# Adding the query bias on VectorE instead of on TensorE, in a fused cross-attention and FFN kernel

## What was changed

The bias matmuls, the padded bias matrix, the row of ones and their preparation are gone. The bias comes in with one value per output feature, `bq_rows[p, j]`, by a DMA on ScalarE's queue, and is scaled once. VectorE adds it as it takes the bank out of PSUM into float32 in SBUF (`q_sum`), which frees the bank; ScalarE rounds that to the high part, and GpSimd subtracts for the low part.

```diff
 # TensorE, project_query
-                if not second:
-                    pe.matmul(dst, bq_hl[:, (4 * h + e) * P:(4 * h + e + 1) * P], ones_row[:, :], start=True, stop=False)
                 for n in range(4 * second, 4 * second + 4):
                     for p, (w, t) in enumerate(((high[WQ], xt_h), (low[WQ], xt_h), (high[WQ], xt_l))):
-                        m = pe.matmul(dst, w[:, KT * h + n, e * P:(e + 1) * P], t[:, n, :], start=False, stop=(n == KT - 1 and p == 2))
+                        m = pe.matmul(dst, w[:, KT * h + n, e * P:(e + 1) * P], t[:, n, :], start=(n == 0 and p == 0),
+                                      stop=(n == KT - 1 and p == 2))
...
 # VectorE, query_weight
-                dve.wait_ge(bq_hi, 2)
-                last = slice(QROWS - 1, QROWS)
-                dve.scalar_tensor_tensor(bq_hl[last, :], bq_copies[last, :], apply[last, WQ:WQ + 1], bq_high[last, :], ALU.mult,
-                                         ALU.subtract).then_inc(bq_ready, 1)
+                dve.tensor_scalar(bq_scaled[:, :], bq_rows[:, :], apply[:, WQ:WQ + 1], None, ALU.mult).then_inc(bq_ready, 1)
...
 # VectorE, query(i, on, h)
-                groups = slice(4 * h, 4 * h + 4)
-                dve.wait_ge(q_hi, 2 * on["a"] + h + 1)
-                dve.tensor_tensor(qf_l[:, groups, :], lin[b][:, :].rearrange("p (g t) -> p g t", g=4), qf_h[:, groups, :],
-                                  ALU.subtract).then_inc(lin_free[b], 1)
+                dve.wait_ge(q_lo, positive(2 * on["a"] + h - 1))
+                dve.wait_ge(lin_ready[b], use + 1)
+                dve.tensor_tensor(q_sum[h].rearrange("p (g t) -> p g t", g=4), lin[b][:, :].rearrange("p (g t) -> p g t", g=4),
+                                  bq_scaled[:, 4 * h:4 * h + 4].unsqueeze(2).broadcast_to([P, 4, P]), ALU.add).then_inc(lin_free[b], 1)
...
 # ScalarE
+            act.dma_start(bq_rows[:, :], bq.rearrange("(j p) -> p j", p=P), allow_slow_non_contiguous=True).then_inc(bq_rows_loaded, 16)
 # ScalarE, query_weight
-                act.activation(bq_high, bq_copies, ACT.Copy, scale=apply[0:QROWS, WQ:WQ + 1]).then_inc(bq_hi, 1)
-                act.activation(bq_hl[0:1, :], bq_copies[0:1, :], ACT.Copy, scale=apply[0:1, WQ:WQ + 1]).then_inc(bq_hi, 1)
 # ScalarE, query_high(i, on, h)
-                b, use = lin_at(i, f"Q{h}")
-                act.wait_ge(lin_ready[b], use + 1)
+                act.wait_ge(*emptied(i, f"Q{h}"))
...
-                act.activation(qf_h[:, 4 * h:4 * h + 4, :], lin[b][:, :].rearrange("p (g t) -> p g t", g=4), ACT.Copy).then_inc(q_hi, 1)
+                act.activation(qf_h[:, 4 * h:4 * h + 4, :], q_sum[h].rearrange("p (g t) -> p g t", g=4), ACT.Copy).then_inc(q_hi, 1)
...
 # GpSimd
+            def query_low(on, h):
+                pool.wait_ge(q_hi, 2 * on["a"] + h + 1)
+                pool.tensor_tensor(qf_l[:, 4 * h:4 * h + 4, :], q_sum[h].rearrange("p (g t) -> p g t", g=4), qf_h[:, 4 * h:4 * h + 4, :],
+                                   ALU.subtract).then_inc(q_lo, 1)
...
+                query_low(on, 0)
                 probs_low(on, 3)
...
+                query_low(on, 1)
                 probs_low(on, 4)
```

More of the change, by code:

```diff
@@ L63 @@
 HIGH_FIRST = ("X0", "X1", "z")
-QROWS = 33
 LATE = 2
@@ L134, in xattn_ffn_kernel @@
         wr_hl = sb("wr_hl", [P, KT, 2 * EXPERTS], F16)
-        bq_hl = sb("bq_hl", [P, D], F16)
-        ones_row = sb("ones_row", [P, P], F16)
         bo_all = sb("bo_all", [P, D])
@@ L145, in xattn_ffn_kernel @@
         amax, amax_all = ({n: sb(f"{name}{n}", [P, PAIRS[n] + (n == WQ)]) for n in PAIRS} for name in ("amax", "amax_all"))
-        bq_rows = sb("bq_rows", [P, D // P])
+        bq_rows, bq_scaled = (sb(n, [P, D // P]) for n in ("bq_rows", "bq_scaled"))
         bq_amax, peak = sb("bq_amax", [P, 1]), sb("peak", [P, 5])
@@ L161, in xattn_ffn_kernel @@
         qt = sb("qt", [STACK, GROUP, KV_HEADS, P], F16)
-        bq_copies = qt[0:QROWS, :, :, :].rearrange("p j g t -> p (j g t)")[:, 0:2 * D].bitcast(F32)
-        bq_high = qt[0:QROWS, :, :, :].rearrange("p j g t -> p (j g t)")[:, 2 * D:3 * D]
+        q_sum = [sb("q_sum", [P, HALF]), wkv_raw[:, 7, :]]
         kv = sb("kv", [P, 2, KV])
@@ L217, in xattn_ffn_kernel @@
         w_loaded = {(n, c): sem(f"w_loaded{n}_{c}") for n in PAIRS for c in range((PAIRS[n] + 1) // 2)}
-        wkv_loaded, bq_rows_loaded, bq_loaded, bkv_loaded, bo_loaded, keys_loaded = (
-            sem(f"{name}_loaded") for name in ("wkv", "bq_rows", "bq", "bkv", "bo", "keys"))
+        wkv_loaded, bq_rows_loaded, bkv_loaded, bo_loaded, keys_loaded = (
+            sem(f"{name}_loaded") for name in ("wkv", "bq_rows", "bkv", "bo", "keys"))
         w_max, w_hi, w_lo = ({n: sem(f"w_{name}{n}") for n in PAIRS} for name in ("max", "hi", "lo"))
@@ L224, in xattn_ffn_kernel @@
         kv_w_hi, kv_w_lo = sem("kv_w_hi"), [sem(f"kv_w_lo{n}") for n in range(2)]
-        bq_max, bq_ready, bq_zero, bq_hi = sem("bq_max"), sem("bq_ready"), sem("bq_zero"), sem("bq_hi")
+        bq_max, bq_ready = sem("bq_max"), sem("bq_ready")
         const_ready = sem("const_ready")
@@ L239, in xattn_ffn_kernel @@
         ctx_hi, ctx_split = sem("ctx_hi"), sem("ctx_split")
-        q_hi = sem("q_hi")
+        q_hi, q_lo = sem("q_hi"), sem("q_lo")
         kv_maxed, kv_spreaded = sem("kv_maxed"), sem("kv_spreaded")
@@ L369, in _ @@
             sp.dma_start(ctx_raw[:, :, :], ctx_t[0]).then_inc(ctx_loaded, 16)
-            sp.dma_start(bq_rows[:, :], bq.rearrange("(p j) -> p j", p=P)).then_inc(bq_rows_loaded, 16)
             load_weight(WQ, wq)
             def key_value_weights():
-                sp.dma_start(bq_copies, bq.partition_broadcast(QROWS)).then_inc(bq_loaded, 16)
                 sp.dma_start(wkv_raw[:, :, :], wkv).then_inc(wkv_loaded, 16)
@@ L414, in stack_queries @@
                 if slot == 1:
-                    j = i if h == 0 else i - 1
-                    sp.wait_ge(*emptied(j, f"Q{h}"))
+                    tile = on["a"] if h == 0 else on["b"]
+                    sp.wait_ge(q_lo, 2 * tile + h + 1)
                     sp.sem_inc(sync_at, 1)
@@ L541, in linear_step @@
                     if at(i, 0):
-                        if step == 0:
-                            pe.wait_ge(bq_ready, 1)
                         pe.wait_ge(w_lo[WQ], KT * unit + (4 if k == 0 else 8))
@@ L647, in _ @@
             pe.wait_ge(ident_done, 2)
-            pe.wait_ge(ones_done, 3)
+            pe.wait_ge(ones_done, 2)
             def tail_iteration(i):
@@ L840, in query @@
                 b, use = lin_at(i, f"Q{h}")
-                groups = slice(4 * h, 4 * h + 4)
-                dve.wait_ge(q_hi, 2 * on["a"] + h + 1)
-                dve.tensor_tensor(qf_l[:, groups, :], lin[b][:, :].rearrange("p (g t) -> p g t", g=4), qf_h[:, groups, :],
-                                  ALU.subtract).then_inc(lin_free[b], 1)
+                if at(i, 0):
+                    dve.wait_ge(*((bq_ready, 1), (kv_w_lo[1], 2))[h])
+                dve.wait_ge(q_lo, positive(2 * on["a"] + h - 1))
+                dve.wait_ge(lin_ready[b], use + 1)
+                dve.tensor_tensor(q_sum[h].rearrange("p (g t) -> p g t", g=4), lin[b][:, :].rearrange("p (g t) -> p g t", g=4),
+                                  bq_scaled[:, 4 * h:4 * h + 4].unsqueeze(2).broadcast_to([P, 4, P]), ALU.add).then_inc(lin_free[b], 1)
             def keys_values(i, on):
@@ L1106, in query_weight @@
                 act.wait_ge(w_apply[WQ], 1)
-                act.wait_ge(bq_loaded, 16)
-                act.wait_ge(bq_zero, 1)
-                act.activation(bq_high, bq_copies, ACT.Copy, scale=apply[0:QROWS, WQ:WQ + 1]).then_inc(bq_hi, 1)
-                act.activation(bq_hl[0:1, :], bq_copies[0:1, :], ACT.Copy, scale=apply[0:1, WQ:WQ + 1]).then_inc(bq_hi, 1)
                 for block in range(BLOCKS[WQ]):
@@ L1168, in value_high @@
                 act.wait_ge(pv_ready, 8 * on["b"])
-                act.wait_ge(ones_done, 3)
+                act.wait_ge(ones_done, 2)
                 act.activation(v_h, kv[:, 1, :].rearrange("p (h d) -> p h d", h=KV_HEADS), ACT.Copy,
@@ L1299, in _ @@
             pool.memset(ones16[:, :], 1.0).then_inc(ones_done, 1)
-            pool.memset(ones_row[:, :], 1.0).then_inc(ones_done, 1)
-            pool.memset(bq_hl[:, :], 0.0).then_inc(bq_zero, 1)
             def weight_max_all(n):
@@ L1349, in probs_low @@
                 pool.tensor_tensor(p_l[par], probs[:, par, :], p_h[par], ALU.subtract).then_inc(p_lo, 1)
+            def query_low(on, h):
+                if "a" not in on:
+                    return
+                pool.wait_ge(q_hi, 2 * on["a"] + h + 1)
+                pool.tensor_tensor(qf_l[:, 4 * h:4 * h + 4, :], q_sum[h].rearrange("p (g t) -> p g t", g=4), qf_h[:, 4 * h:4 * h + 4, :],
+                                   ALU.subtract).then_inc(q_lo, 1)
             def iteration(i):
```

## What the kernel has to compute

```python
Q = layernorm(x) @ Wq + bq            # 32 heads of 32
K = ctx @ Wk + bk                     # 8 heads of 32
V = ctx @ Wv + bv
w = softmax(Q @ K.T / sqrt(32))
x = x + (w @ V) @ Wo + bo
z = layernorm(x) @ A_w.T              # 64 experts x rank 8
z = z * softmax(top_16(layernorm(x) @ Wq_w.T @ keys.T))
x = x + z @ B_w.T * 2.0
```

## The kernel as it stood

| | before |
|---|---|
| time, median of 3 runs | 1651.11 us (1649.21 to 1652.97) |
| profiled execution | 1647.67 us, span 1645.9 us |
| TensorE matmul busy | 1474.1 us (90%) |
| VectorE busy | 1160.1 us (70%) |
| ScalarE busy | 845.1 us (51%) |
| GpSimd busy | 599.0 us (36%) |
| TensorE busy from 800 to 1000 us | 195.83 of 200 us, granted clock 1.00 |
| period of one iteration in the steady part | 45.8 us |
| start of the first matmul | 29.97 us |

### Profiler output for the unedited kernel

One profiled execution on the slowest core, in us unless ns is written; L12 is line 12 of the kernel. 1 busy time (PEld: TensorE's weight loads), 2 busy tenths in 40 slices (PEclk: granted clock), 3 DMA queues, 4 the chain that ended last, 5 costly groups with the idle time before them and its releaser, 6 DMA issues.

```text
span 1645.9 us, 44311 instructions
## 1 busy us (share of the span) xinstructions
PE 1474.1 (90%) x15800; PEld 1033.3 (63%) x15800; DVE 1160.1 (70%) x2424; ACT 845.1 (51%) x1736; POOL 599.0 (36%) x548
## 2 busy tenths in 40 slices
PE   2734589999999999999999999999999999999877
PEld 2624366676666677676666777667666667766533
DVE  6465457777777777777777777777777787777553
ACT  4154655555555555555555555555555555555430
POOL 2222643334333334434333333433433343443220
PEclk9767799999999999999999999999999999999899
DMA  9432455556555555555655555555655555555340
GB/s 362 138 75 57 81 105 126 137 128 147 136 125 124 130 134 123 133 130 137 143 127 129 134 126 136 118 135 126 146 137 131 123 137 129 130 123 116 91 94 26
DMA packets 463364, 209.25 MB, mean 127 GB/s; under 512 B 420283, under 2 KB 444987, under 8 KB 461660
## 3 DMA queue, kind: packets, MB, share of 16 engines
q1 hardware_dynamic: 463324, 208.72, 53.5%
HBM read 66.01 MB, written 16.78 MB: 50 GB/s over the span
## 4 chain that ended last, share of the span: by engine, by line
issue 25%; PE 24%; DVE 17%; POOL 10%; ACT 10%; DMA 7%; SPq 4%; POOLq 1%; ACTq 0%; DVEq 0%
PE lin L516 16%; DMA pt<-wkv_raw 6%; ACT wkv_raw L1162 6%; POOL wkv_raw L1349 4%; SPq L447 4%; POOL ctx_l L1389 4%; PE lin L531 4%; DVE score_max L807 3%; DVE exp_bias L812 3%; DVE b_space L835 2%; PE turn L498 2%; DVE k_stack L859 2%; ACT wkv_raw L1150 2%; DVE kv L852 1%; DVE kv_max L854 1%
## 5 line engine op out<-in xcount | busy, mean ns | idle before, releaser
L1162 ACT ACTIVATE wkv_raw<-scores,exp_bias,exp_scale 128x128 f32<-128x128 f32 x1024 | 384.7, 457 | 439.7 <-DVE exp_bias L812 438.9
L1349 POOL TENSOR_TENSOR wkv_raw<-wkv_raw 128x512 f16<-128x512 f32 x256 | 298.1, 1165 | 703.3 <-ACT wkv_raw L1150 696.3
L531 PE MATMUL lin<-xt_h,wq_space 128*128 128x128 f16 x4096 | 381.5, 221 | 0.9 <-DVE wq_space L712 0.9
L531 PE MATMUL lin<-xt_l,wq_space 128*128 128x128 f16 x2048 | 367.9, 221 | 0.0
L516 PE MATMUL lin<-wo_space,wkv_raw 128*128 128x512 f16 x1536 | 365.5, 381 | 1.3 <-DMA wkv_raw<-b_space 1.3
L531 PEld LDWEIGHTS lin<-xt_h,wq_space 128*128 128x128 f16 x4096 | 320.4, 99 | 1.8 <-DVE wq_space L712 1.2
L812 DVE TENSOR_SCALAR exp_bias<-score_max,exp_scale 128x4 f32<-128x4 f32 x256 | 203.7, 796 | 46.9 <-POOL exp_scale L1337 18.6
L516 PEld LDWEIGHTS lin<-wo_space,wkv_raw 128*128 128x128 f16 x1536 | 142.0, 98 | 148.3 <-issue 3.7
L531 PEld LDWEIGHTS lin<-xt_l,wq_space 128*128 128x128 f16 x2048 | 203.0, 99 | 0.0
L516 PE MATMUL lin<-b_space 128*128 128x512 f16 x768 | 187.9, 385 | 1.4 <-DVE b_space L797 1.4
L807 DVE TENSOR_REDUCE score_max<-scores 128x4 f32<-128x512 f32 x256 | 174.8, 683 | 18.2 <-PE scores L611 15.1
(11 more groups left out here) (134 smaller groups left out, 2458.4 us busy)
## 6 DMA issues: line engine op xcount, KB each, us to landing
x_in<-x SPq DMA_DIRECT2D x32, 512.0 KB, 3.8
ctx_raw<-ctx_t SPq DMA_DIRECT2D x32, 512.0 KB, 3.9
qt<-qf_h SPq DMA_DIRECT2D x512, 32.0 KB, 1.9
wq_space<-x SPq DMA_DIRECT2D x31, 512.0 KB, 3.5
out<-wo_space SPq DMA_DIRECT2D x31, 512.0 KB, 2.9
qt<-qf_l SPq DMA_DIRECT2D x256, 32.0 KB, 2.4
wq_space<-wq SPq DMA_DIRECT2D x4, 1024.0 KB, 10.1
wo_space<-wo SPq DMA_DIRECT2D x4, 1024.0 KB, 9.5
```

The lines of the kernel that those rows point to most:

```text
L531: m = pe.matmul(dst, w[:, KT * h + n, e * P:(e + 1) * P], t[:, n, :], start=False, stop=(n == KT - 1 and p == 2))
L1162: e = act.activation(probs[:, g % 2, head], scores[g % 2][:, head], ACT.Exp, bias=exp_bias[:, g % 2, j:j + 1], scale=exp_scale[:, 0:1])
L1349: pool.tensor_tensor(p_l[par], probs[:, par, :], p_h[par], ALU.subtract).then_inc(p_lo, 1)
```

## Timing with the edit

Change in run time: +1.2%.

| | before | after |
|---|---|---|
| time, median | 1651.16 us (4 runs) | 1670.43 us (1669.04 to 1672.59, 4 runs) |
| ratio to before, 95% interval | | 1.0125 [1.0113, 1.0138] |
| profiled execution's span | 1645.9 us | 1667.8 us |
| first matmul | 29.97 us | 26.13 us |
| period of a tile, mean of 25 | 45.89 us | 46.80 us |

The kernel became slower by 19.3 us, or 1.25%. The period is the distance between GpSimd's additions of `bo` to the residual, 314.88 to 1462.21 us before and 315.28 to 1485.31 us after, over 25. Those 25 tiles cost 22.7 us more (1170.0 against 1147.3), the start gives back 3.8 us, and the rest of the 21.9 us between the two spans, 3 us, lies in the other tiles.

A forecast was written before the change was run, and what follows sets the result against it. The prediction took TensorE to bound the kernel, busy 98% of a 45.8 us tile. A net loss of 0.5 us over 28 tiles costs 14 us, less 2 at the start and some absorbed: 1661 us, range 1635 to 1673 us.

The forecast's parts named there:

- The delayed exponentials: Head 2's exponentials on ScalarE, waiting for VectorE's addition behind the top-k, start at about 831.5, 2.7 us later than before.
- The turn of z: TensorE's turn of z could have come at 836.9 but waits 1.0 us for the gated product, ending at 837.9.
- the small tensor_scalar: VectorE's tensor_scalar after the gate's exponential moves from 834.19 to 835.4 and ends with GpSimd's subtraction at 837.2.
- a tile's net loss: Per tile, a net loss of about 0.5 us; 28 tiles cost 14 us.
- The bias matmuls: On TensorE, eight bias matmuls cost 0.45 us a tile; 32 tiles would give back 14 us if nothing else limited.
- The start: Before the first matmul, two bias activations of 1.1 us each leave the path, giving back another 2 us.
- That some of the loss would be absorbed: Across the kernel, some of the 14 us lost over 28 tiles would be absorbed; no size given.
- The rival: VectorE's tensor_scalar precedes GpSimd's long subtraction, z is in time, kernel ends near 1637 us; faster by over 0.2%: 0.34.

## Afterwards

### Why the prediction was right and wrong

The main cause of the measured loss of 1.25% is a new wait between in-order engines. After the change ScalarE rounds the second half of the query only when VectorE has added the bias to it, VectorE does that only after its top-k, and head 2's exponentials stand behind the rounding in ScalarE's stream. In the kernel before, that one wait put in by hand, with the bias matmuls and GpSimd's work as they were, made the kernel 1.23% slower; the change made it 1.25% slower. Undoing only the order, with ScalarE taking head 2's exponentials first, made the changed kernel 1.01% faster than before; VectorE adding the second half ahead of the top-k made it 1.53% faster. So the change by itself saves time, and the wait costs more than that. GpSimd's added subtractions are not the cause: with them cut to one column in 128 the kernel was still 1.0 to 1.2% slower than before.

In what follows, places in a tile are counted from the first turn, TensorE's first transpose of the iteration; z is the FFN's gated product, which TensorE also transposes. Point by point:

- **The delayed exponentials** were forecast to start 11.07 us after the tile's first turn (at 831.5 us against a turn at 820.43 us), and did, at 11.07 us (841.80 against 830.73). That step was right, and so was the direction.
- **The turn of z** was forecast at 17.5 us after the first turn and came at 17.42 us, against 17.05 us at the median before. The route was a little different: the gate on VectorE took 1.05 us instead of 0.21, beside GpSimd's subtraction of head 2, and the small tensor_scalar was then held 0.92 us, not 1.8. That GpSimd and VectorE hold each other up was forecast; which operation pays was not. Of the wait before z itself 1.0 us was forecast and 1.18 us measured. That these are so close is partly luck: the forecast has TensorE ready for z 0.45 us earlier than before, by the bias matmuls alone; it was ready about 1 us earlier, by half of them (0.22 us) and a wait at head 1 that became 0.7 us shorter.
- **The wait before head 3's value product** was missed. This is the step that failed: the forecast of a tile's net loss, 0.5 us, ended at the turn of z and put every later wait at nothing, and so came to 10 us where 19 us were measured. But head 2's probabilities come late too (GpSimd makes their low part after ScalarE's exponentials), so SyncE's queue is late, and head 3's probabilities are sent to be transposed 1.27 us later in the tile at the median. From the turn `m` before it to head 3's value product TensorE took 1.40 us in every tile before, and 1.83 us at the median after the change. The profiles show where the loss arises: at z a tile is 0.37 us behind the kernel before (medians), at head 3's value product 0.86 us (27.32 against 26.46 us), and the mean period grew by 0.91 us. How large this term is varies: in a second profile of the changed kernel, on another chip, the 1.83 us were 1.70 us, and with the wait put alone into the kernel before, on a third, 1.52 us. The kernel before was not profiled on those chips, so what makes up the rest of the loss there is not shown.
- **The bias matmuls** were booked at 0.45 us a tile, all of it. Only the half that lies between the first turn and the scores of head 3 came in, 0.22 us of it (scores at 11.06 instead of 11.28 us after the first turn). The other half lies just before the next tile's first turn, which waits for VectorE's normalization: TensorE arrives there earlier and waits 8.9 us in 22 tiles instead of 4.0 us, 0.22 us a tile more.
- **A gain was missed as well.** VectorE no longer waits for ScalarE before it reads the first half. With the second addition ahead of the top-k, head 1's value product comes 14.31 us after the first turn instead of 15.25 us; 0.22 us of that are bias matmuls, the other 0.7 us a wait that shrank from 0.94 to 0.20 us. In the kernel as changed this gain is swallowed, because z comes no earlier for it. In the kernel with VectorE's order changed it is kept, and makes that kernel faster than the bias matmuls alone could. The way it takes can be followed in the traces. VectorE passes on the output of the head before sooner, and ScalarE's rounding of the attention output then ends 1.1 us earlier in the tile. SyncE's transposes of it are issued 0.8 us earlier, and head 1's probabilities stand behind them in its queue.
- **The start** was forecast to give 2 us and gave 3.8 us. Besides ScalarE's two activations, VectorE's 1.27 us on the low part of the bias stood behind them: from the scale's reciprocal to the first weight's low part it took 3.7 us before (23.25 to 26.98 us) and 1.0 us after (22.12 to 23.13 us). The reciprocal itself came 1.1 us earlier, when GpSimd's reduction ended earlier; why is open.
- **That some of the loss would be absorbed** was wrong: the 0.37 us by which a tile is late at z were not won back later in it, and head 3's wait was added to them.
- **The rival**, VectorE's tensor_scalar getting in ahead of GpSimd's subtraction, did not happen: in one tile after the change the one starts at 846.52 us and the other at 845.28 us.

The gate's 1.05 us is the same in every tile: from 400 to 1400 us it took 1.046 to 1.052 us after the change (21 tiles) and 0.209 to 0.220 us before (22 tiles). In one tile after the change it ran from 844.28 to 845.33 us beside a GpSimd subtraction from 844.09 to 845.26 us. The Trainium skill, page "SBUF — State Buffer", section "SBUF: two separate sides", says that VectorE and GpSimd take the port pair that they share as an exclusive lock, for the whole instruction, and that a VectorE operation with two inputs in SBUF needs it when GpSimd's operation reads SBUF. Both hold here, and the trace agrees: the gate began 0.19 us after the subtraction and ended 0.07 us after it.

### What to carry to other kernels

When an operation moves to another engine, look up its place in that engine's order, and then at what stands behind its consumer in the consumer's order: here a 0.7 us addition behind a top-k held up exponentials that do not use its result. Follow a delay to every engine that it reaches, DMA queues too, until each has slack again, and not only to the first wait that it makes. A saving on the bounding engine is lost again at the next point where that engine waits for another. Half of this one was lost before the tile's first turn, and in the kernel as changed the other half at z.

### What the runs showed of the hardware

A tiny operation can pay for a large one on another engine: a VectorE operation over 128x64 elements went from 0.21 to 1.05 us in every tile because its start moved to 0.2 us after the start of a GpSimd subtraction of 1.17 us. In the kernel before, a tensor_scalar over 128x4 elements took 2.09 us beside GpSimd's 2.13 us subtraction, and 0.23 us elsewhere in the same tile. VectorE's addition out of PSUM, 128x512, took 0.67 to 0.68 us.

The kernel before ran 0.4% faster on two other chips (1644.7 and 1645.2 us against 1651.2 us), the kernel after only 0.1% faster on one of them (1668.9 against 1670.4 us), so times of different chips are compared here as ratios.
